# Second input buffers, filled two batches ahead, in five stages of a four-layer hybrid model

**Trace summary.** How to read it: one execution, slowest core, us unless ns; L and a number is a source line. 1 busy time by engine, 2 the same in 40 slices (tenths; PEclk the granted TensorE clock), 3 DMA queues, 4 the chain that set the end, 5 groups by cost and what they waited for, 6 DMA issues and landing times. The chain is left out here.

```text
span 15564.8 us, 152765 instructions
## 1 busy us (share of the span) xinstructions
PE 11089.6 (71%) x35656; PEld 5567.7 (36%) x35656; DVE 12225.2 (79%) x11212; ACT 6948.6 (45%) x8851; POOL 10825.2 (70%) x5782
## 2 busy tenths in 40 slices
PE   6537777777777777766677777777777777668466
PEld 3322222222222222243333333333333334366355
DVE  2339999999999999644799999999999997242355
ACT  6544444444444444424444445444444444213144
POOL 0019999999999999200699999999999995004100
PEclk6769999999989999767899999999999999758755
DMA  3337777777777787532566666666666665343411
GB/s 103 100 96 190 191 195 190 196 190 196 190 196 190 190 198 190 151 102 66 151 187 187 189 187 186 187 187 188 189 187 187 187 188 165 82 137 90 101 52 46
DMA packets 1051902, 2482.60 MB, mean 160 GB/s; under 512 B 290401, under 2 KB 388969, under 8 KB 1033649
## 3 DMA queue, kind: packets, MB, share of 16 engines
q1 hardware_dynamic: 1051057, 2473.45, 58.9%
HBM read 2234.19 MB, written 238.73 MB: 159 GB/s over the span
## 5 line engine op out<-in xcount | busy, mean ns | idle before, releaser
L791 POOL TENSOR_TENSOR l1s_p<-l1s_h,l1s_c 128x704 f32<-128x704 f32 x2304 | 3821.0, 1689 | 121.3 <-PE l1s_psY L630 105.1
L791 POOL TENSOR_TENSOR l0s_p<-l0s_h,l0s_c 128x1024 f32<-128x1024 f32 x1536 | 3578.5, 2349 | 81.9 <-PE l0s_psY L630 75.5
L630 PE MATMUL l1s_psY<-l1s_p,l1s_ident 128*128 128x512 f32 (+1 forms) x9216 | 3446.5, 509 | 98.8 <-DVE l1s_yacc L855 89.3
L630 PE MATMUL l0s_psY<-l0s_p,l0s_ident 128*128 128x512 f32 x6144 | 3194.7, 654 | 118.2 <-DVE l0s_yacc L855 108.3
L722 ACT ACTIVATE l1s_a<-l1s_dt,l1s_A 128x704 f32<-128x704 f32 x2304 | 1955.2, 849 | 2526.8 <-DVE l1s_h L844 2520.5
L722 ACT ACTIVATE l0s_a<-l0s_dt,l0s_A 128x1024 f32<-128x1024 f32 x1536 | 1713.5, 1116 | 2538.4 <-DVE l0s_h L844 2524.6
L630 PEld LDWEIGHTS l1s_psY<-l1s_p,l1s_ident 128*128 128x128 f32 x9216 | 1743.8, 208 | 1667.5 <-issue 1405.1
L844 DVE TENSOR_TENSOR_SCAN l0s_h<-l0s_a,l0s_h,l0s_b 128x1024 f32<-128x1024 f32 x936 | 2173.3, 2342 | 0.0
L844 DVE TENSOR_TENSOR_SCAN l1s_h<-l1s_a,l1s_h,l1s_b 128x704 f32<-128x704 f32 x1248 | 2064.2, 1673 | 0.0
L630 PEld LDWEIGHTS l0s_psY<-l0s_p,l0s_ident 128*128 128x128 f32 x6144 | 1262.3, 209 | 1539.9 <-issue 1254.8
L829 DVE TENSOR_TENSOR l1s_b<-l1s_du,l1s_psB 128x704 f32<-128x704 f32 x1872 | 1625.4, 868 | 191.0 <-PE l1s_psB L620 151.0
(11 more groups left out here) (312 smaller groups left out, 15748.8 us busy)
## 6 DMA issues: line engine op xcount, KB each, us to landing
l1s_c<-bc SPq DMA_DIRECT2D x2304, 352.0 KB, 3.7
l0s_c<-bc SPq DMA_DIRECT2D x3072, 256.0 KB, 4.3
l1s_brow<-bc SPq DMA_DIRECT2D x432, 352.0 KB, 4.9
l0s_brow<-bc SPq DMA_DIRECT2D x576, 256.0 KB, 5.3
signs<-l0a_sg SPq DMA_DIRECT2D x32, 768.0 KB, 9.8
l0b_S<-signs SPq DMA_DIRECT2D x16, 1536.0 KB, 12.4
a<-l2b_A SPq DMA_DIRECT2D x16, 1536.0 KB
l2c_A<-a SPq DMA_DIRECT2D x32, 768.0 KB, 11.2
```

Source lines behind the costliest of these rows:

```text
L630: mm = nc.tensor.matmul(psY[:, x:y], ident[:], p[:, n % PB, x:y], start=(n == 0), stop=(n == N - 1))
L791: nc.gpsimd.tensor_tensor(p[:, n % PB, :], h[:, n, :], c_[:, i % CB, :], ALU.mult).then_inc(p_made, 1)
```

**Old kernel.**

| what | value |
|---|---|
| median of 3 runs | 15584.98 us |
| the profiled execution, its own time | 15566.66 us |
| its span | 15564.8 us, 152765 instructions |
| PE busy | 11089.6 us (71%) |
| DVE busy | 12225.2 us (79%) |
| ACT busy | 6948.6 us (45%) |
| POOL busy | 10825.2 us (70%) |
| HBM read, written | 2234.19 MB, 238.73 MB, 159 GB/s over the span |
| mean granted clock of TensorE | 0.85 |
| instructions' own queues | 272 + 573 packets, 4.46 + 4.69 MB |

**Reference program.**

```python
# layer 0: binarised convolution, then a selective scan in K = 4 directions
x_dbl = bilinear(xin, Wl, sl, bl)          # sign(x) @ (s * sign(W)).T + b  -> stage l0b (rows_branch)
dts_r, Bs, Cs = split(x_dbl, [R, R + N])   # 6 + 16 + 16 rows of 4096 positions
y = selective_scan(xs, dts, A, Bs, Cs, D)  # stage l0s
# layer 1: the same scan on the 2-D spectrum of x
xf = rfft2(x, norm="ortho"); att = ss2d(xf); x = x + irfft2(att)   # columns of irfft2 and "x +": stage l1e (idft_cols)
# layer 2: a 1-D FFT over the 4096 tokens of each image
h = relu(bn(layernorm(x) @ w1.T))
X = fft(h, axis=1, norm="ortho")                                   # stage l2b (fft_first), first part of l2c
xr = relu(X.real * rd - X.imag * idg + rb)                         # stage l2c (fft_middle)
xi = relu(X.imag * rd + X.real * idg + ib)
x = x + bn(ifft(xr + 1j * xi).real @ w2.T)                         # l2c, then l2d (fft_last)
x = x + quantized_mlp(layernorm(x))
# layer 3: linear attention and a quantized MLP, each added to x
```

**Change tried.** In l1e, l2b and l2d every input (and, in l1e and l2d, the output) gets a second buffer with its own semaphores; images 0 and 1 are loaded at the start, and image b + 2 is loaded when TensorE has done image b. The stores of l1e and l2d are cut into halves, and the engines of l2b wait for the quarter of `A` that they overwrite instead of for all of it. In l2c the output `D` is doubled, the loads of the next image's first two quarters are put ahead of the store of the current one, and the last store is cut in two. In l0b the stores of pair n are put behind the load of pair n + 2 in the queue. The four-image loops of l1e, l2b, l2c and l2d are unrolled on all engines. No arithmetic changes.

```diff
--- before.py
+++ after.py
@@ -924,20 +924,25 @@
                         sp.dma_start(S[it % 2][:, b], sg_in[q * 2 + b, k].rearrange("c l -> (c l)").rearrange(
                             "(p j x) -> p j x", j=T, x=192)).then_inc(s_loaded[it % 2], 16)
 
+                def store(it):
+                    q, k = it // 4, it % 4
+                    sp.wait_ge(lo_made, START + it + 1)
+                    for m in range(3):
+                        sp.dma_start(b3_out[q, k, 32 * m:32 * m + 32, :], parts[0:32, m, :]).then_inc(stored, 16)
+
+                    sp.dma_start(bc_out[q, k], val[k % 2][0:64, :]).then_inc(stored, 16)
+                    sp.dma_start(sd_out[q, k], parts[64:76, 0, :]).then_inc(stored, 16)
+
                 load(0)
                 for it in range(8):
-                    q, k = it // 4, it % 4
                     if it < 7:
 
                         sp.wait_ge(turned[0], START + it * G)
                         sp.wait_ge(turned[1], START + it * G)
                         load(it + 1)
-                    sp.wait_ge(lo_made, START + it + 1)
-                    for m in range(3):
-                        sp.dma_start(b3_out[q, k, 32 * m:32 * m + 32, :], parts[0:32, m, :]).then_inc(stored, 16)
-
-                    sp.dma_start(bc_out[q, k], val[k % 2][0:64, :]).then_inc(stored, 16)
-                    sp.dma_start(sd_out[q, k], parts[64:76, 0, :]).then_inc(stored, 16)
+                    if it:
+                        store(it - 1)
+                store(7)
                 sp.wait_ge(stored, START + 8 * 5 * 16)
 
...
@@ -1816,48 +1821,55 @@
     with ExitStack() as ctx:
         t = Names(nc, ctx, tag)
         K2 = table_in.shape[0]
-        G = t.sb("G", [K2, 6144])
-        x, o, o1 = t.sb("x", [64, 6144]), t.sb("o", [64, 6144]), t.sb("o1", [64, 2, 512])
+        G, x, o = ([t.sb(f"{name}{i}", [rows, 6144]) for i in range(2)] for name, rows in (("G", K2), ("x", 64), ("out", 64)))
         table = t.sb("table", [K2, 64])
         ps = [t.ps(f"ps{i}") for i in range(4)]
         sem = t.sem
-        weights_loaded, g_loaded, x_loaded, inv_mm, added, stored = map(
-            sem, ("weights_loaded", "g_loaded", "x_loaded", "inv_mm", "added", "stored"))
-        npart = len(parts_in(0, G))
+        weights_loaded, inv_mm, added = map(sem, ("weights_loaded", "inv_mm", "added"))
+        g_loaded, x_loaded, stored = ([sem(f"{name}{i}") for i in range(2)] for name in ("g_loaded", "x_loaded", "stored"))
+        npart = len(parts_in(0, G[0]))
         t.start()
         with nc.Block() as block:
             @block.sync
             def _(sp):
                 sp.dma_start(table[:], table_in).then_inc(weights_loaded, 16)
-                with sp.Fori(0, 4) as b:
-                    sp.wait_ge(inv_mm, START + b * 12)
-                    for dst, src in parts_in(b, G):
-                        sp.dma_start(dst, src).then_inc(g_loaded, 16)
-                    sp.wait_ge(added, START + b * 12)
-                    sp.dma_start(x[:], x_in(b)).then_inc(x_loaded, 16)
-                    sp.wait_ge(added, START + b * 12 + 12)
-                    sp.dma_start(x_out(b), o[:]).then_inc(stored, 16)
-                sp.wait_ge(stored, START + 64)
+
+                def load(b):
+                    for dst, src in parts_in(b, G[b % 2]):
+                        sp.dma_start(dst, src).then_inc(g_loaded[b % 2], 16)
+                    sp.dma_start(x[b % 2][:], x_in(b)).then_inc(x_loaded[b % 2], 16)
+
+                load(0)
+                load(1)
+                for b in range(4):
+                    for q in range(2):
+                        sp.wait_ge(added, START + b * 12 + q * 6 + 6)
+                        sp.dma_start(x_out(b)[:, 32 * q:32 * q + 32, :], o[b % 2][:, q * 3072:q * 3072 + 3072]).then_inc(stored[b % 2], 16)
+                    if b < 2:
+                        sp.wait_ge(inv_mm, START + b * 12 + 12)
+                        load(b + 2)
+                for q in range(2):
+                    sp.wait_ge(stored[q], START + 64)
 
             @block.tensor
             def _(pe):
                 pe.wait_ge(weights_loaded, START + 16)
-                with pe.Fori(0, 4) as b:
-                    pe.wait_ge(g_loaded, START + b * 16 * npart + 16 * npart)
+                for b in range(4):
+                    pe.wait_ge(g_loaded[b % 2], START + b // 2 * 16 * npart + 16 * npart)
                     for c in range(12):
                         pe.wait_ge(added, START + b * 12 + max(c - 3, 0))
-                        nc.tensor.matmul(ps[c % 4][0:64, :], table[:], G[:, c * 512:c * 512 + 512], start=True,
+                        nc.tensor.matmul(ps[c % 4][0:64, :], table[:], G[b % 2][:, c * 512:c * 512 + 512], start=True,
                                          stop=True).then_inc(inv_mm, 1)
 
             @block.vector
             def _(dve):
-                with dve.Fori(0, 4) as b:
-                    dve.wait_ge(x_loaded, START + b * 16 + 16)
-                    dve.wait_ge(stored, START + b * 16)
+                for b in range(4):
+                    dve.wait_ge(x_loaded[b % 2], START + b // 2 * 16 + 16)
+                    dve.wait_ge(stored[b % 2], START + b // 2 * 32)
                     for c in range(12):
                         dve.wait_ge(inv_mm, START + b * 12 + c + 1)
                         l = slice(c * 512, c * 512 + 512)
-                        nc.vector.tensor_tensor(o[:, l], ps[c % 4][0:64, :], x[:, l], ALU.add).then_inc(added, 1)
+                        nc.vector.tensor_tensor(o[b % 2][:, l], ps[c % 4][0:64, :], x[b % 2][:, l], ALU.add).then_inc(added, 1)
 
 
 class TokenNorm:
...
-        table_loaded, h_loaded, mm_done, out_act, out_dve, stored = map(
-            t.sem, ("table_loaded", "h_loaded", "mm_done", "out_act", "out_dve", "stored"))
+        table_loaded, mm_done, out_act, out_dve = map(t.sem, ("table_loaded", "mm_done", "out_act", "out_dve"))
+        h_loaded = [t.sem(f"h_loaded{i}") for i in range(2)]
+        stored = [t.sem(f"stored{q}") for q in range(4)]
         t.start()
         with nc.Block() as block:
             @block.sync
             def _(sp):
                 sp.dma_start(table[:], table_in).then_inc(table_loaded, 16)
-                with sp.Fori(0, 4) as b:
-                    sp.wait_ge(mm_done, START + b * 32)
-                    sp.dma_start(h[:], h_in[b].rearrange("(p n) c -> p n c", p=64)).then_inc(h_loaded, 16)
+
+                def load(b):
+                    sp.dma_start(h[b % 2][:], h_in[b].rearrange("(p n) c -> p n c", p=64)).then_inc(h_loaded[b % 2], 16)
+
+                load(0)
+                load(1)
+                for b in range(4):
                     for q in range(4):
                         sp.wait_ge(out_act, START + b * 16 + q * 4 + 4)
                         sp.wait_ge(out_dve, START + b * 16 + q * 4 + 4)
                         sp.dma_start(a_out[b, :, q * 16 * C:(q + 1) * 16 * C],
-                                     A[:, 16 * q:16 * q + 16, :].rearrange("p n c -> p (n c)")).then_inc(stored, 16)
-                sp.wait_ge(stored, START + 256)
+                                     A[:, 16 * q:16 * q + 16, :].rearrange("p n c -> p (n c)")).then_inc(stored[q], 16)
+                    if b < 2:
+                        sp.wait_ge(mm_done, START + b * 32 + 32)
+                        load(b + 2)
+                for q in range(4):
+                    sp.wait_ge(stored[q], START + 64)
 
             @block.tensor
             def _(pe):
                 pe.wait_ge(table_loaded, START + 16)
-                with pe.Fori(0, 4) as b:
-                    pe.wait_ge(h_loaded, START + b * 16 + 16)
+                for b in range(4):
+                    pe.wait_ge(h_loaded[b % 2], START + b // 2 * 16 + 16)
                     for i in range(32):
                         pe.wait_ge((out_act, out_dve)[i % 2], START + b * 16 + max(i - 4, -2) // 2 + 1)
                         for j in range(2):
-                            mm = nc.tensor.matmul(ps[i % 4][:, j, :], table[:, 2 * i + j, :], h[:, 2 * i + j, :], start=True, stop=True)
+                            mm = nc.tensor.matmul(ps[i % 4][:, j, :], table[:, 2 * i + j, :], h[b % 2][:, 2 * i + j, :], start=True, stop=True)
                         mm.then_inc(mm_done, 1)
 
             def copies(eng, odd, done, copy):
-                with eng.Fori(0, 4) as b:
+                for b in range(4):
                     for i in range(odd, 32, 2):
                         eng.wait_ge(mm_done, START + b * 32 + i + 1)
-                        if i < 2:
-                            eng.wait_ge(stored, START + b * 64)
+                        if i % 8 < 2:
+                            eng.wait_ge(stored[i // 8], START + b * 16)
                         copy(A[:, 2 * i:2 * i + 2, :], ps[i % 4][:]).then_inc(done, 1)
...
@@ -2137,21 +2160,33 @@
             def _(sp):
```

(113 more changed lines are left out.)

**Forecast.** The prediction took TensorE's idle waits for late-issued loads in five stages outside the untouched scans as what counts: 115 + 62 + 50 + 75 + 45 = 347 us less, giving 15,240 us, range 15,150 to 15,360 us.

**Effect.** Run time went down by 2.2%.

The kernel after takes 15226.94 us (median of 4 runs, 15221.41 to 15234.63), the kernel before 15587.31 us in the same comparison (4 runs, 15567.19 to 15592.63). The ratio is 0.9775, with a 95% interval of 0.9763 to 0.9787: 360 us less. The profiled execution has a span of 15226.1 us, 338.7 us shorter than the one of before; the scans differ by 5 us between the two traces, and one execution is not the median.

What follows compares the result with a forecast made beforehand.

Steps and rivals of the forecast that it cites:

- Stage l0b: In l0b, loads running under a whole pair would return about 115 us of TensorE's 165.3 us in six load waits.
- this rival use of the stores' time: In l0b, ScalarE's first pass over each pair already waits 20.0 us in total for stores, which would compete with a load.
- Stage l2b: In l2b, three quarters of TensorE's 101.3 us of input waits could go, 76 us; transfers almost set the pace: 62 us.
- Stage l2c: In l2c, at most 65 us of TensorE's 86.9 us of input waits could go; 50 us credited.
- Stage l1e: In l1e, the image period falls from 45.8 to about 30 us, needed by DMA: 45 us, first load kept.
- Stage l2d: In l2d, transfers of about 29 us per image set the end and hide nearly all compute: 75 us.
- Unrolling: In four stages, more instructions to fetch, nothing taken off; if engines starve, about 15,630 us; chance of slower 0.02.

**Why the prediction was right, and where its terms were not.**

**The main cause.** The kernel became 360 us faster, about 320 us of it because the loads of the next image are issued a whole image earlier, so that TensorE and all behind it no longer sit idle for them; in stage l0b, where two input buffers existed already, the load is issued ahead of the stores of an earlier pair. With everything else of the change kept and the loads issued as late as before, the kernel took 15546.37 us, only 37 us less than before. With the four loops unrolled and nothing else it took 15579.39 us against 15583.32 us, no measurable difference.

**Forecast and outcome.** The prediction was 15,240 us, with a gain of 347 us; measured were 15226.94 us and 360 us. The sum came out close because errors of some 60 us with opposite signs cancelled.

**Stage l0b: predicted 115 us, measured 55 us.** Here the size of the term failed. The prediction took TensorE's 165.3 us of load waits as six waits of the kind that the new order removes. By the timeline the first is the stage's own first load, 50.3 us, most of it idle time from the stage before, and it is still there (50.2 us). The other five are about 23 us each, 115 us together. The first two of the six, before (start us, length us, engine, what [idle before]):

```profile
633.92 3.64 PE L956 MATMUL l0b_psT<-l0b_ident,l0b_S 128*96 128x128 bf16 x32 [50.30 <-DMA l0b_S<-signs]
...
708.98 3.65 PE L956 MATMUL l0b_psT<-l0b_ident,l0b_S 128*96 128x128 bf16 x32 [22.93 <-DMA l0b_S<-signs]
```

All five are gone, but only 55 us of time with them. In four plain pairs the step from store to store fell from about 59 to about 45 us, not by 23 us, since ScalarE now waits 8.3 us in each for the stores of two pairs earlier: it overwrites their buffer sooner. One of these waits, after:

```profile
746.86 1.20 ACT L1005 ACTIVATE l0b_val<-l0b_psM,l0b_par 76x512 f32<-76x512 f32 x1 [8.33 <-DMA s<-l0b_parts]
```

The fifth load wait, at the turn of the outer loop (pairs 3 and 4), gave nothing: ScalarE and VectorE made their last passes over pair 3 during it. The two steps there were 31.0 and 63.5 us before, 31.0 and 63.7 us after. The prediction had named this rival use of the stores' time (its row showed 20.0 us of such waits) and took 50 us off for it, but from a total that still held the first load. With the new order alone the kernel took 51 us less than before; with more buffers for the stored rows as well it took 115 us less, and ScalarE's waits for stores, 62.4 us in sum, were gone; 29.4 us of these had been there before the change.

**Stage l2b: predicted 62 us, measured 68.1 us.** The first load stays and the other three go: right, TensorE's waits for loads fell from 101.3 to 35.0 us. That the transfers would nearly set the pace was wrong: TensorE runs one stretch of 164.17 us for the four images without a gap, and the DMA engines are busy 0.66 of the stage.

**Stage l2c: predicted 50 us, measured 65.7 us.** The prediction took 15 us off the three quarters of the waits that could go. TensorE's waits for loads fell from 86.9 to 30.4 us, 56.5 us; TensorE's busy time fell by 5.8 us more, with the granted clock up from 0.90 to 0.96 over the stage. At the stage's end the halved last store lets the next stage begin sooner: VectorE's first idle time there fell from 16.4 to 12.9 us.

**Stage l1e: predicted 45 us, measured 68.3 us.** The mechanism was right: transfers set the pace. So was their size, 30 us per image. In the old gap of 30.4 us between a store and the next addition the DMA engines were busy, and in the 16 us behind it idle (kernel before, columns as in the windows of whole stages):

```profile
13509.00:13539.00 30.00, 7.08 (x8) 1.67 (x8) 0.00 (x0) 0.00 (x0) 0.00 (x0) 0.50 0.96 159
13539.00:13555.00 16.00, 13.92 (x16) 3.53 (x16) 7.93 (x12) 0.00 (x0) 0.00 (x0) 0.50 0.00 0
```

DMA share times length of the stage gives 113 us before and 115 us after, so about 29 us per image in both. What was mis-sized is the stage around them. The prediction took three steps of 30 us between images and left the rest of the stage as it was. But the load of the first image and the store of the last lie in that rest. The three steps took 20.7, 26.5 and 26.0 us, 73 us in place of 91, and the rest became 4 us shorter.

**Stage l2d: predicted 75 us, measured 90.9 us.** Here the mechanism failed. The prediction had the transfers set the end, with nearly all of the computation hidden behind them. Measured, VectorE sets it: once image 0 is there, it waits for loads only 9.5 us in 101 us. Its waits for loads in the whole stage fell from 115.4 to 27.3 us, 88.1 us less, which is nearly all of the gain.

In both stages some of the gain is not that of early loads. Against the kernel whose loads were issued late, early loads gave 53.1 us in l1e and 74.9 us in l2d. The other 15.2 and 16.0 us came with the doubled outputs and halved stores, to which the prediction gave nothing. That 74.9 us is so near to the predicted 75 us is luck in part, since it rested on the wrong engine.

**Unrolling: predicted no cost, and none was seen.** The Trainium skill, in "Runtime: NRT & Kernel Launch", section "Instruction fetch mechanics", holds that a taken branch outside the fetched window stalls the engine, and gives this as one reason why kernels prefer full unrolling. The ratio of 0.9998 (0.9989 to 1.0008) with the loops alone unrolled shows no such gain here, where each turn of a loop began with a wait for a load. Whether loops would cost something once the loads are early was not tried.

**What to carry to other kernels.**

Where an engine waits for a load at each turn, ask when the load is issued: a second buffer pays only if the queue reaches the load early, past stores that wait for late work. Before crediting a total of waits, take out the first load of the stage, and the waits behind which another engine was still finishing. Then look at what the faster pace overwrites sooner: in l0b the buffers of the stored rows took back 8.3 of 23 us per pair, and twice as many of them returned 7 us. Last, where transfers are thought to set the pace, look at which engine still waits for them: a high DMA share over the stage did not tell l1e, where VectorE waited for each load, from l2d, where it hardly did.

**What the runs showed of the hardware that was not expected.**

```profile
13690.00:13730.00 40.00, 40.00 (x127) 40.00 (x126) 8.73 (x16) 7.66 (x16) 0.00 (x0) 0.50 0.55 189
13730.00:13770.00 40.00, 40.00 (x127) 40.00 (x126) 8.92 (x16) 7.18 (x15) 0.00 (x0) 0.50 0.74 226
```

In the middle of l2c, with TensorE 97% busy, it was 1.00:

```profile
14100.00:14200.00 100.00, 96.93 (x633) 78.72 (x632) 32.68 (x64) 45.15 (x95) 61.90 (x63) 1.00 0.39 95
```

The matmuls of l2b use 64 rows of the array and 192 columns each, those of l2c 96 or 128 rows and 96 to 384 columns; whether either is the reason was not tried. The Trainium skill, in "TensorE: Matmul & The Clock Gate", section "Part 1: The HAM clock gate", ties the full clock to how busy the array has been; by the windows above, being busy in the sense of this profile was not enough in l2b. So closing the gaps gave l2b no faster clock.

The bytes per time that the DMA engines reach differ by stage. Of the kernel after, l1e moved 159 GB/s at a share of 0.96, l2b 199 GB/s at 0.66, which is 166 against about 300 GB/s for a full share. The packets of the two stretches:

```profile
DMA packets 50024, 19.12 MB, mean 159 GB/s; under 512 B 50021, under 2 KB 50021, under 8 KB 50021
```

```profile
DMA packets 2698, 39.56 MB, mean 199 GB/s; under 512 B 336, under 2 KB 336, under 8 KB 336
```

The mean packet is 382 B in l1e and 14.7 KB in l2b. The Trainium skill, in "DMA: Bandwidth & Descriptors", section "Specifications", gives 512 B as the least transfer at line rate; the trace agrees in direction. The two stages differ in more than the packet, though: the tiles of l1e span 64 and 66 partitions, those of l2b 64 and 128. Which of the two sets the rate was not tried.
